# V accumulated in a turning bank over all 16 slots, and V and P turned in one bundle

## The chip, the cores and the metric

The kernel runs on one core of a Trainium2 chip. The metric is the device time of one execution in microseconds (us); lower is better. TensorE (PE in the rows) does matmuls and transposes, VectorE (DVE), ScalarE (ACT) and GpSimd (POOL) do the rest, SyncE (SP) issues the DMAs. The engines have their own instruction streams and meet on semaphores. Matmuls write to PSUM, eight banks of 128 x 512 float32.

## The reference, cut to what matters

Two inputs of 512 rows are normalised and go through a cross attention with 32 heads, each with a context of 1024 rows, and then through a small memory block with a gate.

```python
q = (layernorm(x) @ Wq); k = ctx @ Wk; v = ctx @ Wv          # (2, 512, 32, 128), (2, 1024, 32, 128)
score = q @ k.T / sqrt(128) + position_bias
score = where(mask, score, -inf)
probs = softmax(score)
x = x + tanh(g_xattn) * ((probs @ v) @ Wo)                    # summed over the heads
x = x + tanh(g_ffn) * memory_block(layernorm(x))              # the tail
```

In the mask only a narrow window of keys is open for each of the two inputs. The kernel finds the window at run time and takes the path `attend_tight`, which works on 192 keys for each of the two inputs (TK = 384 together, in three tiles of 128: TT = 3).

## The kernel before

All large products are made in a split form: each operand is a high part (written by ScalarE, a copy rounded to float32r) and a low part (VectorE: value less high part, helper `less`), and a product is three matmuls (high x high, high x low, low x high). One projection over the model width of 1024 is thus 8 x 3 = 24 matmuls.

The order of the work is written out by hand, per engine, in `head(g, first, last)`. `run_paired` (line 377) runs head 0, then a loop of six turns over five heads, then head 31. Work of three heads is interleaved on TensorE. Within `head(g)` (line 1878):

- Scores of head g, eight query tiles, in the two halves of `score_ps`; VectorE adds the bias and takes the row minimum (line 1222), ScalarE takes the exponential (line 2363).
- 16 slots, numbered by i. In each slot of a head g > 0 stands one output product of head g-1 (`out_p`, line 1809, three matmuls of 512 columns, in turn into `head_ps` and `proj_ps[1]`). VectorE adds it to y (`add_p`, line 1176), and `out_p` of slot i waits for the add of slot i-2. In slots 0 to 11 two of the 24 V matmuls of head g stand ahead of the output product (`v_mms`, line 1835, into `proj_ps[0]`). In the even slots 2 to 12 one more score stands between them. Head 0 has no output products; its V is made in the start, right after K and the first half of Q.
- VectorE's own queue in these slots: a score in each even slot, an add in each, and the split of the next K weight behind add 3 and of the next Q weight behind add 7 (lines 1242 to 1245), in every head but the last.
- V, which comes out transposed, is copied to `vT` by ScalarE (behind the exponential of tile 5, line 2391) and turned by three transposes into `turn_ps[0]` right behind slot 15; ScalarE and VectorE then split it (`v_all`).
- Four fills of 18 matmuls each make K and Q of head g+1 (`kq`). Behind the first fill P tiles 0 and 1 are turned (four transposes each, `turn_p`, into `turn_ps[0]` and `turn_ps[1]`) and split. Behind the second fill stand P x V of tile 0 (`pv`) and the turn of P tile 2; behind the fourth P x V of tiles 1 and 2.
- In the last head the fills are transposes of the tail (`turn`, line 1502) in place of K and Q. They use the two halves of `score_ps` and wait for loads that SP issues in `load_tail` (line 594), which begins with a wait for `v_ps` of the last head and then loads `wu_in`, and behind it the rest.

Behind head 31 come its 16 output products and the tail, `rest` (lines 986, 1605 and 2169). There VectorE works with few pauses.

## Time and profile before

| what | us |
|---|---|
| median of three runs (1404.14, 1409.5, 1410.3) | 1409.5 |
| the profiled execution: its own time | 1409.61 |
| the profiled execution: span from first to last instruction | 1407.4 |
| TensorE busy in the span | 1335.8 (95%) |
| VectorE busy | 912.2 (65%) |
| ScalarE busy | 493.7 (35%) |
| GpSimd busy | 201.6 (14%) |
| mean granted TensorE clock | 0.981 of full speed |
| matmuls | 6755 |

The profile is one execution. Busy time is what the records of an engine cover; the ends of matmuls are modelled and one matmul begins while the one before it ends, so on TensorE distances from start to start tell more than durations. Heads 0 to 31 fill the span from about 67 to 1278 us; one ordinary head takes 37.9 us.

### The profile page before, as it was taken

The numbers are of one execution on the slowest core, as the hardware profiler recorded it, in microseconds if no ns is written. First come the engines' busy times: TensorE is split into PE (matmuls) and PEld (weight loads), VectorE is DVE, ScalarE is ACT, GpSimd is POOL, SyncE is SP. The second block draws the span as 40 slices with busy tenths as digits, with TensorE's granted clock in tenths as the row PEclk, the third lists the DMA queues.
The fourth block names the chain that finished last, engine by engine and source line by source line (L and its number), as shares of the span: only waits on it lengthen the run. The fifth ranks groups of instructions, "written<-read, shape, count | busy, mean of one in ns | idle before, by whom it ended". The sixth has DMA issues, their size and how long they took to land.

```text
span 1407.4 us, 21916 instructions
## 1 busy us (share of the span) xinstructions
PE 1335.8 (95%) x6755; PEld 1107.5 (79%) x6755; DVE 912.2 (65%) x1790; ACT 493.7 (35%) x1074; POOL 201.6 (14%) x280
## 2 busy tenths in 40 slices
PE   2899999999999999999999999999999999997887
PEld 2788888888888888888888887888888888874554
DVE  6656666766666566666666666666656676667754
ACT  3343333333333333333333333333333333333242
POOL 0011111111111011111111111111111111101450
PEclk9999999999999999999999999999999999998987
DMA  8132222222222222222222222222222222230003
GB/s 255 31 89 82 79 82 83 70 75 76 83 83 77 64 77 68 80 80 84 76 76 69 81 82 82 78 65 73 72 79 83 83 69 81 68 94 18 1 1 122
DMA packets 149199, 108.07 MB, mean 77 GB/s; under 512 B 9938, under 2 KB 142036, under 8 KB 148948
## 3 DMA queue, kind: packets, MB, share of 16 engines
q1 hardware_dynamic: 149076, 106.48, 25.2%
q8 instruction: 72, 1.18, 0.4%
q14 instruction: 51, 0.42, 0.1%
HBM read 102.26 MB, written 4.19 MB: 76 GB/s over the span
## 4 chain that ended last, share of the span: by engine, by line
PE 85%; DVE 9%; issue 3%; ACT 1%; DMA 1%; DVEq 0%; SPq 0%; ACTq 0%
PE proj_ps L1489 43%; PE head_ps L1480 12%; PE proj_ps L1480 12%; PE score_ps L1480 5%; PE turn_ps L1475 4%; PE head_ps L1874 4%; DVE y L1182 2%; PE out_ps L1874 2%; DVE stats L868 1%; PE proj_ps L1543 1%; DVE probs_n L1222 1%; PE turn_ps L1480 1%; PE turn_ps L1566 1%; DVE probs L1182 1%; DVE hT L857 1%
## 5 line engine op out<-in xcount | busy, mean ns | idle before, releaser
L1489 PE MATMUL proj_ps<-xnT_p,wq 128*128 128x512 f32 x1536 | 365.5, 394 | 1.6 <-DVE xnT_p L857 1.6
L1489 PEld LDWEIGHTS proj_ps<-xnT_p,wq 128*128 128x128 f32 x1536 | 286.5, 189 | 60.0 <-DVE xnT_p L857 1.8
L783 POOL TENSOR_TENSOR bias_n<-bias_n,hide_n 128x192 f32<-128x192 f32 x256 | 158.8, 627 | 1093.6 <-DMA bias_n<-in_fside_Bx32xSxS_dram 1041.0
L2363 ACT ACTIVATE probs_n<-probs_n,row 128x192 f32<-128x192 f32 x256 | 116.9, 457 | 357.8 <-DVE row L1222 352.8
L1480 PE MATMUL head_ps<-wo,oT_p 128*128 128x512 f32 x768 | 233.0, 411 | 6.2 <-DVE probs L1182 3.5
L1480 PE MATMUL proj_ps<-wo,oT_p 128*128 128x512 f32 x768 | 225.9, 402 | 0.0
L1489 PE MATMUL proj_ps<-ctxT_n,wv 128*128 128x384 f32 x768 | 195.5, 338 | 0.0
L1489 PEld LDWEIGHTS proj_ps<-ctxT_n,wv 128*128 128x128 f32 x768 | 141.6, 188 | 30.3
L857 DVE TENSOR_TENSOR pT<-turn_ps,pT 128x512 fp32r<-128x512 f32 x96 | 63.4, 688 | 148.8 <-ACT pT L2088 148.8
L1480 PEld LDWEIGHTS proj_ps<-wo,oT_p 128*128 128x128 f32 x768 | 137.1, 188 | 28.0 <-DVE y L1182 15.3
L858 DVE SCALAR_TENSOR_TENSOR qT_p<-proj_ps,qT_p 128x512 fp32r<-128x512 f32 x64 | 44.3, 692 | 173.7 <-ACT qT_p L2088 173.6
L1489 PE MATMUL proj_ps<-ctxT_n,wk 128*128 128x384 f32 x768 | 153.1, 348 | 1.7 <-DVE ctxT_n L857 1.7
L1480 PEld LDWEIGHTS head_ps<-wo,oT_p 128*128 128x128 f32 x768 | 127.3, 190 | 34.2 <-DVE y L1182 16.1
L1489 PEld LDWEIGHTS proj_ps<-ctxT_n,wk 128*128 128x128 f32 x768 | 134.5, 193 | 2.0 <-DVE ctxT_n L857 2.0
L1480 PEld LDWEIGHTS score_ps<-kT_n,qT_p 128*128 128x128 f32 x768 | 117.7, 190 | 16.8 <-DVE row L1222 8.8
L1480 PE MATMUL score_ps<-kT_n,qT_p 128*128 128x192 f32 x768 | 118.0, 270 | 8.1 <-DVE row L1222 7.7
L2088 ACT ACTIVATE pT<-turn_ps 128x512 fp32r<-128x512 f32 x96 | 54.0, 597 | 188.6 <-PE turn_ps L1475 188.6
L1182 DVE SCALAR_TENSOR_TENSOR probs<-proj_ps,row,probs 128x512 f32<-128x512 f32 x128 | 95.7, 748 | 26.4 <-PE proj_ps L1480 26.4
L1182 DVE SCALAR_TENSOR_TENSOR probs<-head_ps,row,probs 128x512 f32<-128x512 f32 x128 | 95.7, 748 | 17.5 <-PE head_ps L1480 10.2
L2088 ACT ACTIVATE qT_p<-proj_ps 128x512 fp32r<-128x512 f32 x64 | 38.3, 598 | 196.2 <-PE proj_ps L1489 196.2
L1182 DVE SCALAR_TENSOR_TENSOR y<-proj_ps,row,y 128x512 f32<-128x512 f32 x128 | 95.7, 748 | 11.0 <-PE proj_ps L1480 9.7
L1182 DVE SCALAR_TENSOR_TENSOR y<-head_ps,row,y 128x512 f32<-128x512 f32 x128 | 95.9, 749 | 5.1 <-PE head_ps L1480 0.7
(201 smaller groups left out, 1365.5 us busy)
## 6 DMA issues: line engine op xcount, KB each, us to landing
bias_n<-in_fside_Bx32xSxS_dram SPq DMA_DIRECT2D x256, 96.0 KB, 2.4
raw<-in_L_xattn_Wk_dram SPq DMA_DIRECT2D x32, 512.0 KB, 4.0
raw<-in_L_xattn_Wq_dram SPq DMA_DIRECT2D x32, 512.0 KB, 4.0
raw<-in_L_xattn_Wv_dram SPq DMA_DIRECT2D x32, 512.0 KB, 4.2
raw<-in_L_xattn_Wo_dram SPq DMA_DIRECT2D x32, 512.0 KB, 3.4
probs<-in_x_dram SPq DMA_DIRECT2D x4, 512.0 KB, 7.7
y<-in_x_dram SPq DMA_DIRECT2D x1, 2048.0 KB, 10.8
out_dram<-probs SPq DMA_DIRECT2D x4, 512.0 KB, 2.7
```

The source lines that it names most:

```text
L783: nc.gpsimd.tensor_tensor(bias_n[:, n % 4, :], bias_n[:, n % 4, :], hide_n[:, n, :], ALU.add).then_inc(bias_masked, 1)
L857: return V.tensor_tensor(dst, src, hi.bitcast(F32), ALU.subtract)
L858: return V.scalar_tensor_tensor(out=dst, in0=src, scalar=scale, in1=hi.bitcast(F32), op0=ALU.mult, op1=ALU.subtract)
L868: did(V.bn_stats(stats[:, t, k, :], src[:, t, k * BANK:(k + 1) * BANK]), wait=(k == 1))
L1182: V.scalar_tensor_tensor(out=y_b[:, qt, cols], in0=OUT_PAIRED[i % 2][:, :], scalar=coef_p[:, b * QT + qt:b * QT + qt + 1], in1=y_b[:, qt, ...
L1222: V.tensor_tensor_reduce(probs_tile(t), score_half[t % 2][:, 0:KW], bias_n[:, t % 4, :], -1.0, NO_SCORE, ALU.add, ALU.min, negmax_p[:, t:t ...
L1475: last = pe.transpose(dst[:, n * P:(n + 1) * P], blk, ident[:])
L1480: mm = pe.matmul(dst, a, b, start=(n == 0), stop=(n == len(pairs) - 1))
L1489: return pe.matmul(dst[:, 0:cols.stop - cols.start], w[m][:, a, c * DH:(c + 1) * DH], src[:, b, c, cols], start=(n == 0), stop=(n == 3 * N ...
L1874: mm = pe.matmul(PV_BANKS[b][:, :], v_n[rows, a, n, :], pT[rows, n % 2, h, :], start=(n == b and (a, h) == PASSES[0]), stop=(n == b + 1 an ...
L2088: return A.activation(dst, src, ACT.Copy, scale=scale)
L2363: A.activation(probs_tile(t), probs_tile(t), ACT.Exp, bias=negmax_p[:, t:t + 1], scale=-1.0, accum_out=rowsum_p[:, t:t + 1]).then_inc(exp_ ...
```

## The change

V of head g is accumulated in `turn_ps[1]` instead of `proj_ps[0]`, and its 24 matmuls are dealt over all 16 slots, one and two in turn, in head 0 too, so that they leave the start. V is turned into the first half of `score_ps`. The turn of V and those of all three P tiles stand together behind the first fill (18 K matmuls of the next head), V first. P tile 2 is turned into the second half of `score_ps`. The wait of P's turn for V's split moves to the first P x V; V's turn waits for the scores of the head to be read. The copy to `vT` moves behind the last exponential. K of the next head no longer waits for `vT`, nor V for the split of Q. In the last head TensorE waits for the split of the first fill's four transposes ahead of V's turn, and for the split of all P tiles ahead of the second fill, as P and V now use the same halves of `score_ps` as the fills.

```diff
+        P_BANKS = [turn_ps[0], turn_ps[1], score_half[1]]
+        V_BANK_N, V_TURNED = turn_ps[1], score_half[0]
...
                 def v_all(g):
                     dve.wait_ge(v_hi, g + 1)
-                    less(v_n[:, LO, :, :].rearrange("p t d -> p (t d)"), turn_ps[0][:, 0:TK],
+                    less(v_n[:, LO, :, :].rearrange("p t d -> p (t d)"), V_TURNED[:, 0:TK],
                          v_n[:, HI, :, :].rearrange("p t d -> p (t d)")).then_inc(v_lo, 1)
 
                 def pT_tile(g, n):
                     dve.wait_ge(pT_hi, TT * g + n + 1)
-                    less(pT[:, n % 2, LO, :], turn_ps[n % 2][:, :], pT[:, n % 2, HI, :]).then_inc(pT_lo, 1)
+                    less(pT[:, n % 2, LO, :], P_BANKS[n][:, :], pT[:, n % 2, HI, :]).then_inc(pT_lo, 1)
...
-                    v_all(g)
                     make_coef_p(g)
...
                     fill(0)
+                    v_all(g)
                     pT_tile(g, 0)
                     pT_tile(g, 1)
-                    if not last:
+                    if last:
+                        pT_tile(g, 2)
+                    else:
                         weight("v", g + 1)
                     fill(1)
                     if not last:
                         kq(g + 1, 0)
-                    pT_tile(g, 2)
+                        pT_tile(g, 2)
                     weight("o", g)
...
-                def v_mms(g, ns, first=False):
+                def v_mms(g, ns):
                     if ns[0] == 0:
                         pe.wait_ge(weight_lo["v"], g + 1)
-                        pe.wait_ge(kq_lo, 1 if first else 3 * g + 3)
                     for n in ns:
-                        mm = project(proj_ps[0], "v", ctxT_n, slice(0, TK), n)
+                        mm = project(V_BANK_N, "v", ctxT_n, slice(0, TK), n)
...
+                def turn_v(g):
+                    pe.wait_ge(vT_sb, g + 1)
+                    pe.wait_ge(score_sb, T * g + T)
+                    turn_blocks(V_TURNED, [vT[:, k * P:(k + 1) * P] for k in range(TT)]).then_inc(v_turned, 1)
+
                 def turn_p(g, n):
 
                     if n == 0:
                         pe.wait_ge(exp_done, T * g + T)
-                        pe.wait_ge(v_lo, g + 1)
-                    if n >= 2:
-                        pe.wait_ge(pT_lo, TT * g + n - 1)
-                    turn_blocks(turn_ps[n % 2], [probs_block(n, qt) for qt in range(QT)]).then_inc(p_turned, 1)
+                    turn_blocks(P_BANKS[n], [probs_block(n, qt) for qt in range(QT)]).then_inc(p_turned, 1)
...
                     if n == 0:
                         pe.wait_ge(y_sb, 2 * YG * g)
+                        pe.wait_ge(v_lo, g + 1)
...
                     for i in range(2 * YG):
-                        if not first and i < 12:
-                            v_mms(g, range(2 * i, 2 * i + 2))
+                        v_mms(g, range(3 * (i // 2) + i % 2, 3 * (i // 2) + 1 + 2 * (i % 2)))
                         if i % 2 == 0 and 2 <= i < 2 * T - 2:
                             scores(i // 2 + 1)
                         if not first:
                             out_p(g - 1, i)
-
-                    pe.wait_ge(vT_sb, g + 1)
-                    pe.wait_ge(pT_lo, TT * g)
-                    turn_blocks(turn_ps[0], [vT[:, k * P:(k + 1) * P] for k in range(TT)]).then_inc(v_turned, 1)
...
-                            free = ((vT_sb, g + 1), (y_sb, 2 * YG * g), (kq_lo, 3 * g + 4))
+                            free = (None, (y_sb, 2 * YG * g), (kq_lo, 3 * g + 4))
...
                     fill(0)
-                    turn_p(g, 0)
-                    turn_p(g, 1)
+                    if last:
+                        pe.wait_ge(turned_hi, FILLS_PAIRED[0][-1] + 1)
+                        pe.wait_ge(turned_lo, splits(FILLS_PAIRED[0][-1] + 1))
+                    turn_v(g)
+                    for n in range(TT):
+                        turn_p(g, n)
+                    if last:
+                        pv(g, 0)
+                        pe.wait_ge(pT_lo, TT * H)
                     fill(1)
-                    pv(g, 0)
-                    turn_p(g, 2)
+                    if not last:
+                        pv(g, 0)
                     fill(2)
                     fill(3)
                     pv(g, 1)
...
-                free = (None, None, (vT_sb, 1))
+                free = (None, None, (kq_lo, 1))
...
-                v_mms(0, range(3 * NC), True)
...
                         if t == 2 and not last:
                             weight("q", g + 1, (kq_ps, 3 * g + 3))
-                        if t == 5 and not first:
-                            vT_all(g)
-                    v_all(g)
+                    vT_all(g)
...
                     fill(0)
+                    v_all(g)
                     pT_tile(g, 0)
                     pT_tile(g, 1)
-                    if not last:
+                    if last:
+                        pT_tile(g, 2)
+                    else:
                         weight("v", g + 1, (v_ps, g + 1))
...
-                vT_all(0)
```

## Rows read from the trace of the kernel before

**Rows 1.** The page, busy time of TensorE and one costly group.

```profile
PE 1335.8 (95%) x6755; PEld 1107.5 (79%) x6755; DVE 912.2 (65%) x1790; ACT 493.7 (35%) x1074; POOL 201.6 (14%) x280
...
L2088 ACT ACTIVATE pT<-turn_ps 128x512 fp32r<-128x512 f32 x96 | 54.0, 597 | 188.6 <-PE turn_ps L1475 188.6
```

**Rows 2.** Timeline of TensorE, ordinary head: start, duration, line, operation, idle before.

```profile
631.92 0.85 PE L1480 MATMUL head_ps<-wo,oT_p 128*128 128x512 f32 x3
...
635.39 0.86 PE L1480 MATMUL proj_ps<-wo,oT_p 128*128 128x512 f32 x3
...
636.74 0.88 PE L1480 MATMUL head_ps<-wo,oT_p 128*128 128x512 f32 x3
...
638.51 0.52 PE L1489 MATMUL proj_ps<-ctxT_n,wv 128*128 128x384 f32 x2
638.87 0.47 PE L1480 MATMUL score_ps<-kT_n,qT_p 128*128 128x192 f32 x3
639.18 0.94 PE L1480 MATMUL head_ps<-wo,oT_p 128*128 128x512 f32 x3
...
644.11 0.94 PE L1480 MATMUL head_ps<-wo,oT_p 128*128 128x512 f32 x3
...
647.99 0.96 PE L1480 MATMUL head_ps<-wo,oT_p 128*128 128x512 f32 x3
648.79 0.94 PE L1480 MATMUL proj_ps<-wo,oT_p 128*128 128x512 f32 x3
649.57 0.49 PE L1475 MATMUL turn_ps<-ident,vT 128*128 128x128 f32 x3
```

**Rows 3.** Timeline of VectorE, the same head: split of oT, adds 3, 4 and 12.

```profile
630.84 0.69 DVE L857 TENSOR_TENSOR oT_p<-head_ps,oT_p 128x512 fp32r<-128x512 f32 x1 [0.21 <-ACT oT_p L2088]
...
636.28 0.75 DVE L1182 SCALAR_TENSOR_TENSOR probs<-proj_ps,row,probs 128x512 f32<-128x512 f32 x1 [0.30 <-PE proj_ps L1480]
636.95 1.22 DVE L857 TENSOR_TENSOR wk<-raw,wk 128x1024 fp32r<-128x1024 f32 x1
...
638.36 0.74 DVE L1182 SCALAR_TENSOR_TENSOR probs<-head_ps,row,probs 128x512 f32<-128x512 f32 x1
...
647.18 0.75 DVE L1182 SCALAR_TENSOR_TENSOR y<-head_ps,row,y 128x512 f32<-128x512 f32 x1
```

**Rows 4.** Timeline of TensorE, third score of a head that begins a loop turn.

```profile
672.83 0.58 PE L1480 MATMUL score_ps<-kT_n,qT_p 128*128 128x192 f32 x3 [0.70 <-DVE row L1222]
```

**Rows 5.** Timeline of TensorE, the start and head 0.

```profile
47.22 4.35 PE L1489 MATMUL proj_ps<-ctxT_n,wv 128*128 128x384 f32 x24
...
74.06 1.59 PE L1480 MATMUL score_ps<-kT_n,qT_p 128*128 128x192 f32 x6 [2.50 <-DVE row L1222]
...
75.94 5.34 PE L1489 MATMUL proj_ps<-ctxT_n,wk 128*128 128x384 f32 x18
```

**Rows 6.** Timeline of VectorE, the start: two normalised tiles of the second half.

```profile
50.69 1.53 DVE L884 TENSOR_SCALAR xn_stage<-y,moments,token 128x1024 f32<-128x1024 f32 x2
```

**Rows 7.** Busy time by stretch: PE, PEld, DVE, ACT, POOL busy, granted clock, DMA share, GB/s.

```profile
60.00:63.00 3.00, 3.00 (x7) 2.42 (x8) 0.00 (x0) 0.00 (x0) 0.00 (x0) 0.50 0.00 0
```

**Rows 8.** Timeline of SP, the first load of the tail.

```profile
1256.50 0.34 SPq L597 DMA_DIRECT2D wu_in<-in_L_ffn_Wu_dram  x1
```

**Rows 9.** Timeline of TensorE, last head: O11, first turn of the tail, what follows.

```profile
1256.24 0.86 PE L1480 MATMUL proj_ps<-wo,oT_p 128*128 128x512 f32 x3
...
1261.93 1.06 PE L1519 MATMUL score_ps<-ident,wu_in 128*128 128x128 f32 x8 [0.90 <-DMA wu_in<-in_L_ffn_Wu_dram]
...
1265.06 1.04 PE L1475 MATMUL turn_ps<-ident,probs_n 128*128 128x128 f32 x8
1266.04 0.71 PE L1519 MATMUL score_ps<-ident,wq_in 64*128 64x64 f32 x8
...
1270.36 1.04 PE L1519 MATMUL score_ps<-ident,av_in 128*128 128x128 f32 x8
```

**Rows 10.** Timeline of VectorE, last head: splits of the tail's third and fourth turn.

```profile
1265.30 1.29 DVE L857 TENSOR_TENSOR wuT<-score_ps,wuT 128x512 fp32r<-128x512 f32 x2 [0.78 <-ACT wuT L2088]
```

More of the change, by code:

```diff
@@ L2368, in vT_all @@
                     act.wait_ge(v_turned, g)
-                    copy(vT[:, 0:TK], proj_ps[0][:, 0:TK]).then_inc(vT_sb, 1)
+                    copy(vT[:, 0:TK], V_BANK_N[:, 0:TK]).then_inc(vT_sb, 1)
                 def v_all(g):
@@ L2373, in v_all @@
                     act.wait_ge(pv_done, TT * g)
-                    copy(v_n[:, HI, :, :].rearrange("p t d -> p (t d)"), turn_ps[0][:, 0:TK]).then_inc(v_hi, 1)
+                    copy(v_n[:, HI, :, :].rearrange("p t d -> p (t d)"), V_TURNED[:, 0:TK]).then_inc(v_hi, 1)
                 def pT_tile(g, n):
@@ L2378, in pT_tile @@
                     act.wait_ge(pv_done, TT * g + max(n - 1, 0))
-                    copy(pT[:, n % 2, HI, :], turn_ps[n % 2][:, :]).then_inc(pT_hi, 1)
+                    copy(pT[:, n % 2, HI, :], P_BANKS[n][:, :]).then_inc(pT_hi, 1)
                 def head(g, first, last):
@@ L2406, in head @@
                         kq(g + 1, 0)
-                    pT_tile(g, 2)
+                        pT_tile(g, 2)
                     weight("o", g, (y_ps, 2 * YG * g))
```

## The prediction, made before the changed kernel was run

> **What bounds the kernel now.** I read the page's engine shares first: TensorE is busy for 95% of the span [rows 1]. But ends of matmuls are modelled, so a high share doesn't say that it never waits. So I went on to the timeline of TensorE for one ordinary head and took distances from start to start. In it, the head from 631 us, the output products are called O0 to O15 (groups of three matmuls, in turn to head_ps and proj_ps). TensorE is at its own speed where nothing holds it: a score group takes 0.31 (638.87 to 639.18), two V matmuls 0.36 (638.51 to 638.87; 0.35 below, 0.175 for one), and from O4 to 638.51, 1.77 less 0.35 for two V matmuls, leaves 0.71 for each of two output products [rows 2]. These are the terms of the sum.
>
> Then the timeline of VectorE beside it. It adds each output product to y, and a product may start only when the add two before it is done, because two banks alternate. Add 12 starts at 647.18 and O14 at 647.99, 0.81 later; O14 to O15 takes 0.80 and O15 to the turn of V 0.78, against 0.71 unhindered [rows 2, 3]. The last four slots hold no V matmul, and there VectorE sets the pace. The reader is to see that this isn't the only such place. Add 3 starts at 636.28, the weight split of K stands behind it (636.95), and add 4 starts only at 638.36; O6 follows at 639.18, 0.82 after add 4, the same distance [rows 2, 3]. So O6 is released by VectorE too, but TensorE arrives at just that time: from the score at 638.87 to O6 is 0.31, the group's own time. Two V matmuls in each slot hide this wait exactly. O10 (644.11) is the same behind the weight split of Q [rows 2].
>
> **Part 1: spreading V over 16 slots.** The work stays the same: 24 V matmuls, now 1 and 2 in turn instead of 2 in each of the first 12 slots. Only the waits move. Step by step for an ordinary head:
> - Before O3 stand 6 V matmuls instead of 8: 2 x 0.175 = 0.35 earlier. O0 itself waits for the split of oT, which ends at 630.84 + 0.69 = 631.53; TensorE would be there at 631.92 - 0.17 = 631.75 [rows 2, 3]. It holds, with 0.2 to spare. Bounds for this term: -0.35 to -0.17.
> - From O3 to O6 the chain is O3, add 3, weight split, score, add 4, O6 = 3.79 (635.39 to 639.18), none of it touched. From O7 to O10 it is the same chain with the Q weight, and O3 to O10 is 644.11 - 635.39 = 8.72 in all [rows 2]. After the change slots 4 to 10 hold 10 V matmuls instead of 14, but the interval stays 8.72: TensorE arrives at O6 and at O10 0.35 early each time, and waits. So the interval gives back nothing, and 4 x 0.175 = 0.70 of matmuls are pushed behind O10.
> - From O10 to the end of the slots before: 649.57 - 644.11 = 5.46, with 2 V matmuls and VectorE's brake [rows 2]. After: 6 output products at 0.71, one of them released late and 0.07 longer, 8 V matmuls at 0.175 and one score 0.31 = 6.04. Here V covers all waits: O14 comes 0.71 + 0.175 after O13, later than add 12 permits. This is +0.58.
> Sum for an ordinary head: -0.35 + 0.58 = +0.23, say +0.21 to +0.23. Seen as waits: 5.46 less the unhindered work in it (4.26 + 0.07 + 0.35 + 0.31 = 4.99) is 0.47, which is removed; 2 x 0.35 are opened at the weight splits. Bounds -0.1 (O6 and O10 each let through 0.15 earlier) to +0.45 (O0 held and single V matmuls 0.01 dearer). 25 heads x 0.21 = **+5.3**.
>
> At each new turn of the loop over five heads VectorE comes late, and TensorE waits 0.70 idle at the third score (672.83) [rows 4]. Five heads show it. There the 0.35 won ahead of O3 only lengthen this wait: +0.56 each, **+2.8**. The other 25 are heads 1 to 30 without these five.
>
> **Part 2: one bundle of turns.** V and the three P tiles are turned in one go behind 18 K matmuls. The number of transposes is the same (15 a head), and I price it at nothing. The copy of V to vT is now asked for at O15 and must be done when the 18 K matmuls are (3.2 us later); ScalarE has one exp and one copy in between, about 1. It is hidden; were it not, TensorE would wait for the rest. The wait for v_lo moves from the P turns to PV: ScalarE and VectorE do V before P now, 0.5 each, and 18 projection matmuls (1.05 + 2.8) lie between turn and PV. K of the next head no longer waits for vT. None of these were late before. Unknown is what a switch between transposes and matmuls costs; there are two fewer. I take 0; between -0.1 and +0.1 a head.
>
> **Part 3: head 0.** Its V matmuls leave the start (24 in 4.35 us at 47.22) [rows 5]. The gain there is nothing: the normalised rows of the second half that are turned next are written from 50.69 on, the first by 51.5 [rows 6], and V ended at 51.6. In head 0 the V matmuls fall between scores that wait for VectorE: before the scores at 74.06 TensorE sat idle for 2.50 [rows 5]. Sixteen fit ahead of that point; behind it stand two scores (0.6) and eight V matmuls (1.4), so K starts at 76.1 instead of 75.94. The 18 K matmuls took 5.34 there, 0.30 each, against 0.175: the clock was the lower one of its two levels (1.2 GHz). The same drop is in the stretch 60 to 63: granted clock 0.50 [rows 5, 7]. With V in the gaps the engine has hardly a pause before K, so I expect the full clock there: K then takes 3.2 and ends at 79.3 instead of 81.1, less the turns of V and of the third P tile that now follow it, 0.4 net of what they took elsewhere: **-1.4**. If the clock falls all the same: +1.4.
>
> The row of 60 to 63 shows the low clock after a stretch in which TensorE only transposed and paused [rows 7]. The Trainium skill, "TensorE: Matmul & The Clock Gate", Part 4: PE-mode transpose, says that transposes don't count as busy for the clock. By that rule the start loses its full clock earlier, as V no longer stands ahead of the transposes; the trace agrees as far as the row goes.
>
> Worked out from rows: of the 32 transposes there 16 are on the chain of splits. At the lower level 384 columns took 0.125 longer [rows 5], so 128 columns take 0.04, and 16 of them up to 0.7. Bounds 0 to +0.7; I take **+0.3**.
>
> **Part 4: the last head.** Here is the dearest step, and it isn't on TensorE. SP loads the first tensor of the tail (wu_in) when V is complete, and it is issued at 1256.50, 0.26 after the last V, which ends where O11 begins, at 1256.24 [rows 8, 9]. The first turn of the tail waits for this transfer and starts at 1261.93 [rows 9]. After the change V is complete only at O15. This head has no weight splits, so nothing stalls: O11 has 18 V matmuls ahead of it instead of 24 (1256.24 - 1.05 = 1255.2), and O15 follows 4.2 later (1.2 + 1.06 + 0.88 + 1.06) at 1259.4: V is complete 3.2 us later. Queued behind that wait on SP are all other loads of the tail; they have time, this one has none. The whole tail moves by **+3.2**.
> Next, the turns of V and P share the two score banks with the tail's own turns and so wait for all four of them to be split, at 1265.30 + 1.29 = 1266.6 [rows 10] (old times), where before P was turned at 1265.06 between them and the next tail turn came at 1266.04 [rows 9]. Then: turn V and P0 0.9, the copy of P0 0.6 by ScalarE [rows 1] (V's copy overlaps with the turn), split 0.7 [rows 3], PV 0.7, then the third tile's copy and split, 1.3 and some 0.3 of releases, and only then the next tail turn: 1271.1, 5.0 late. What it regains: PV and the third turn stood before 1270.36, about 1.2 [rows 9]. Net **+3.8**. The pause of 5 us ahead can put the clock on its lower level, which I price at 0.3 (0 to 1.2: 15 transposes and one PV at the lower level). VectorE's long chain to the end starts with these results and shifts with them; nothing hides it. Last head: **+7.3**, bounds 5.5 to 9.
>
> **Sum.** 5.3 + 2.8 - 1.4 + 0.3 + 7.3 = +14.3 against the profiled execution's 1409.6 us (span 1407.4); the median of the three runs is 1409.5. Forecast 1424.
>
> **Rivals.**
> A: the change gains. The last four slots give back 0.5 per head and the weight splits open no wait, because the releases at O6 and O10 aren't as tight as read. For it: at O6 and O10 the timeline shows no idle time of TensorE. Against: the distance of 0.81 or 0.82 from add to product is the same at O6 and at O14. Then 30 x -0.5 = -15, with -1.1 and +7.3: 1401. It decides where the releases come over 0.1 earlier than TensorE's new arrival. 0.08.
> B: both effects cancel in the ordinary heads (single V matmuls hide better than I think, the switches give 0.1 to 0.2): 0 in all heads 1 to 30, +7.3 - 1.1: 1416. 0.17.
> C: my forecast, 1418 to 1431. 0.65.
> D: the low clock also comes into head 0 and the last head in full, and single V matmuls cost 0.01 more each: 2.8 + 1.7 more, and 24 x 0.01 x 30 = 7: 1435. 0.10.
> That the spreading doesn't happen isn't possible: the order is written out.
>
> **Range.** 1414 to 1431 leaves out A, the lower part of B and most of D. What this measurement can tell from no change is about 0.5%, 7 us: slower is over 1416.5. C and D are slower, B lies within it but for a third above the bound, A is mostly faster, and 0.04 at C's lower edge falls short of it: faster 0.07, same 0.16, slower 0.77.
>
> **What would show it.** O12 to O15 without VectorE's brake; a TensorE wait at O6 and O10 for y, with O3 to O10 still 8.7; ordinary heads 0.2 longer; the load of wu_in about 3.2 later after the last O0, and 7 us more from that head to the end. If O3 to O10 becomes shorter than 8.5, the chain of adds isn't what I read, and A is right.

## The result, and the profile after the change

The changed kernel takes 1426.77 us (median of 4 runs, 1425.8 to 1428.76) beside 1409.9 for the kernel before (4 runs, 1404.14 to 1411.32). The ratio is 1.0129, its 95% interval 1.0099 to 1.0159: slower by 1.0 to 1.6%. The profiled execution took 1426.84, its span is 1425.0 and its mean granted clock 0.972 (before: 1409.61, 1407.4, 0.981).

The page of the changed kernel answers to [rows 1]:

```profile
PE 1345.1 (94%) x6755; PEld 1118.9 (79%) x6755; DVE 906.3 (64%) x1790; ACT 494.5 (35%) x1074; POOL 196.2 (14%) x280
```

The same 6755 matmuls, and TensorE's share of the span fell although its busy time rose by 9.3. The page can't say where, so I cut both spans at two points that every head has, the first output product (O0) of head 1 and that of head 31. First the kernel before, its timeline of TensorE (start, duration, line, operation), with the first half of Q, the second half, the first scores, O0 of head 1 and O0 of head 31:

```profile
41.74 5.64 PE L1489 MATMUL proj_ps<-xnT_p,wq 128*128 128x512 f32 x24
...
67.05 0.81 PE L1480 MATMUL score_ps<-kT_n,qT_p 128*128 128x192 f32 x6
...
97.94 0.85 PE L1480 MATMUL head_ps<-wo,oT_p 128*128 128x512 f32 x3
...
1243.06 0.85 PE L1480 MATMUL head_ps<-wo,oT_p 128*128 128x512 f32 x3
```

The same timeline of the changed kernel, with the turns of the start and K of head 0 besides (the last bracket is the idle time before, and what ended it):

```profile
40.26 5.64 PE L1494 MATMUL proj_ps<-xnT_p,wq 128*128 128x512 f32 x24
50.15 1.94 PE L1480 MATMUL turn_ps<-ident,xn_stage 128*128 128x128 f32 x8 [4.25 <-DVE xn_stage L887]
...
59.72 8.56 PE L1494 MATMUL proj_ps<-xnT_p,wq 128*128 128x512 f32 x24 [1.41 <-DVE xnT_p L860]
68.12 0.81 PE L1485 MATMUL score_ps<-kT_n,qT_p 128*128 128x192 f32 x6
...
77.33 3.30 PE L1494 MATMUL proj_ps<-ctxT_n,wk 128*128 128x384 f32 x18
...
97.39 0.88 PE L1485 MATMUL head_ps<-wo,oT_p 128*128 128x512 f32 x3
...
1248.82 0.86 PE L1485 MATMUL head_ps<-wo,oT_p 128*128 128x512 f32 x3
```

| stretch, us | before | after | change | predicted |
|---|---|---|---|---|
| start of the span to O0 of head 1 | 97.94 | 97.39 | -0.55 | -1.1 |
| O0 of head 1 to O0 of head 31 (30 heads) | 1145.12 | 1151.43 | +6.31 | +8.1 |
| O0 of head 31 to the end | 164.34 | 176.18 | +11.84 | +7.3 |
| span | 1407.4 | 1425.0 | +17.6 | +14.3 |

**An ordinary head after the change.** Timeline of TensorE; it answers to [rows 2] (O0 to O15 are the head's 16 output products, its slots). In order: O0, O3, the score ahead of O6, O6, O10, O14, and K of the next head, which begins where the slots end:

```profile
634.09 0.86 PE L1485 MATMUL head_ps<-wo,oT_p 128*128 128x512 f32 x3
...
637.39 0.86 PE L1485 MATMUL proj_ps<-wo,oT_p 128*128 128x512 f32 x3
...
640.51 0.57 PE L1485 MATMUL score_ps<-kT_n,qT_p 128*128 128x192 f32 x3
641.16 0.95 PE L1485 MATMUL head_ps<-wo,oT_p 128*128 128x512 f32 x3
...
646.07 0.96 PE L1485 MATMUL head_ps<-wo,oT_p 128*128 128x512 f32 x3
...
650.35 0.85 PE L1485 MATMUL head_ps<-wo,oT_p 128*128 128x512 f32 x3
...
652.08 3.32 PE L1494 MATMUL proj_ps<-ctxT_n,wk 128*128 128x384 f32 x18
```

VectorE in the same head, adds 3, 4 and 12; it answers to [rows 3]:

```profile
638.28 0.75 DVE L1185 SCALAR_TENSOR_TENSOR probs<-proj_ps,row,probs 128x512 f32<-128x512 f32 x1 [0.29 <-PE proj_ps L1485]
...
640.36 0.75 DVE L1185 SCALAR_TENSOR_TENSOR probs<-head_ps,row,probs 128x512 f32<-128x512 f32 x1
...
649.32 0.75 DVE L1185 SCALAR_TENSOR_TENSOR y<-head_ps,row,y 128x512 f32<-128x512 f32 x1 [0.18 <-PE head_ps L1485]
```

Two distances tell the story. O6 still stands 0.80 behind the start of add 4 (640.36 to 641.16), the least distance, as before, though TensorE's score ahead of it began 0.65 earlier, not 0.31: here it waits 0.34, and no bracket shows it, because the modelled end of the score covers it. At O14 it is the other way: 1.03 behind add 12 instead of 0.81, so VectorE no longer holds it. O3 to O10 is 8.68 (8.72 before), O10 to the end of the slots 6.01 (5.46 before). The end is the turn of V before and K of the next head after.

At a new turn of the loop the third score waits longer; it answers to [rows 4], where the idle time was 0.70:

```profile
675.42 0.58 PE L1485 MATMUL score_ps<-kT_n,qT_p 128*128 128x192 f32 x3 [1.14 <-DVE row L1225]
```

**The last head.** SyncE's issue of wu_in, then TensorE: O15, the first turn of the tail, the turn of wq, and the first output product of head 31. They answer to [rows 8, 9]:

```profile
1265.58 0.34 SPq L600 DMA_DIRECT2D wu_in<-in_L_ffn_Wu_dram  x1
```

```profile
1265.32 0.86 PE L1485 MATMUL proj_ps<-wo,oT_p 128*128 128x512 f32 x3
1271.12 1.94 PE L1524 MATMUL score_ps<-ident,wu_in 128*128 128x128 f32 x8 [4.95 <-DMA wu_in<-in_L_ffn_Wu_dram]
...
1282.96 0.71 PE L1524 MATMUL score_ps<-ident,wq_in 64*128 64x64 f32 x8 [1.47 <-DVE pT L860]
...
1295.54 0.96 PE L1485 MATMUL head_ps<-wo,oT_p 128*128 128x512 f32 x3 [0.29 <-DVE oT_p L860]
```

TensorE sits idle for 4.95 until the load has landed; before it was 0.90. Then it turns 8 blocks in 1.94 where 1.06 was enough before, because the granted clock is low, as the windows of the changed kernel show (bounds, length, busy time of the engines, and behind them the clock as a share of full speed):

```profile
1270.00:1275.00 5.00, 3.32 (x15) 2.81 (x16) 1.38 (x2) 1.43 (x3) 0.00 (x0) 0.57 0.79 186
1275.00:1280.00 5.00, 3.54 (x17) 3.17 (x16) 2.51 (x4) 2.39 (x5) 0.00 (x0) 0.50 0.77 184
```

### The profile page after: what moved, and what is told of

It reads as the page before. It is cut to its first block, busy times and chain, and to the rows that moved or that the text cites. A ratio compares the mean times of both kernels' runs of the same rounds, so it can differ in the third digit from the quotient of the medians.

```text
span 1425.0 us, 21822 instructions
## 1 busy us (share of the span) xinstructions
PE 1345.1 (94%) x6755; PEld 1118.9 (79%) x6755; DVE 906.3 (64%) x1790; ACT 494.5 (35%) x1074; POOL 196.2 (14%) x280
## 4 chain that ended last, share of the span: by engine, by line
PE 77%; DVE 13%; issue 7%; ACT 1%; DMA 1%; DVEq 1%; SPq 0%; ACTq 0%
PE proj_ps L1494 34%; PE head_ps L1485 11%; PE proj_ps L1485 10%; PE turn_ps L1494 6%; PE head_ps L1881 4%; PE score_ps L1485 3%; PE turn_ps L1480 2%; DVE probs L1185 2%; PE score_ps L1480 2%; DVE y L1185 2%; PE out_ps L1881 2%; DVE probs_n L1225 2%; DVE stats L871 1%; DVE wk L860 1%; DVE wq L860 1%
## 5 line engine op out<-in xcount | busy, mean ns | idle before, releaser
L786 POOL TENSOR_TENSOR bias_n<-bias_n,hide_n 128x192 f32<-128x192 f32 x256 | 153.4, 606 | 1104.3 <-DMA bias_n<-in_fside_Bx32xSxS_dram 1053.2
L1485 PE MATMUL proj_ps<-wo,oT_p 128*128 128x512 f32 x768 | 220.7, 395 | 0.0
L1494 PE MATMUL turn_ps<-ctxT_n,wv 128*128 128x384 f32 x768 | 217.1, 339 | 0.0
L1494 PEld LDWEIGHTS turn_ps<-ctxT_n,wv 128*128 128x128 f32 x768 | 143.6, 188 | 31.0
L1485 PEld LDWEIGHTS head_ps<-wo,oT_p 128*128 128x128 f32 x768 | 128.9, 190 | 35.5 <-DVE probs L1185 12.4
L1485 PEld LDWEIGHTS proj_ps<-wo,oT_p 128*128 128x128 f32 x768 | 141.8, 188 | 13.1
L1494 PE MATMUL proj_ps<-ctxT_n,wk 128*128 128x384 f32 x768 | 146.9, 339 | 1.7 <-DVE ctxT_n L860 1.7
L1485 PEld LDWEIGHTS score_ps<-kT_n,qT_p 128*128 128x128 f32 x768 | 112.6, 189 | 30.8 <-DVE row L1225 20.6
L1485 PE MATMUL score_ps<-kT_n,qT_p 128*128 128x192 f32 x768 | 123.8, 276 | 6.7 <-DVE row L1225 6.2
L1225 DVE CUSTOM_DVE_ANT_0 probs_n<-score_ps,bias_n 128x192 f32<-128x192 f32 x256 | 89.2, 349 | 1.8 <-POOL bias_n L786 1.7
L860 DVE TENSOR_TENSOR v_n<-score_ps,v_n 128x384 fp32r<-128x384 f32 x32 | 17.9, 558 | 83.6 <-ACT v_n L2096 83.6
```

The source lines that it names most:

```text
L786: nc.gpsimd.tensor_tensor(bias_n[:, n % 4, :], bias_n[:, n % 4, :], hide_n[:, n, :], ALU.add).then_inc(bias_masked, 1)
L860: return V.tensor_tensor(dst, src, hi.bitcast(F32), ALU.subtract)
L1225: V.tensor_tensor_reduce(probs_tile(t), score_half[t % 2][:, 0:KW], bias_n[:, t % 4, :], -1.0, NO_SCORE, ALU.add, ALU.min, negmax_p[:, t:t ...
L1485: mm = pe.matmul(dst, a, b, start=(n == 0), stop=(n == len(pairs) - 1))
L1494: return pe.matmul(dst[:, 0:cols.stop - cols.start], w[m][:, a, c * DH:(c + 1) * DH], src[:, b, c, cols], start=(n == 0), stop=(n == 3 * N ...
```

## The experiments

Every kernel is the changed kernel with one edit or a few. The table sets them side by side, cut at the same points (the last three columns, from one profiled execution each). All were timed against the kernel before on the same chip.

| kernel | median, us | ratio to before [95%] | start to O0(1) | 30 heads | last head to end |
|---|---|---|---|---|---|
| changed | 1426.77 | 1.0129 [1.0099, 1.0159] | 97.39 | 1151.43 | 176.18 |
| e1_two_per_slot | 1413.87 | 1.0033 [1.002, 1.0045] | 95.03 | 1142.61 | 172.96 |
| e2_dealt_to_waits | 1406.81 | 0.9975 [0.9961, 0.9989] | 96.06 | 1130.69 | 177.45 |
| e3_load_not_behind_v | 1419.13 | 1.0073 [1.0047, 1.0099] | 94.08 | 1151.30 | 171.32 |
| e4_turns_ahead_of_fill | 1419.77 | 1.0077 [1.005, 1.0104] | 96.03 | 1151.32 | 170.95 |
| e5_combined | 1400.51 | 0.9935 [0.991, 0.996] | 96.06 | 1130.36 | 171.98 |
| e6_q_split_last | 1412.7 | 1.0019 [1.0004, 1.0034] | 98.35 | 1139.25 | 176.40 |
| e7_fill_the_wait | 1427.84 | 1.0143 [1.0115, 1.0172] | 94.55 | 1151.42 | 178.03 |
| e8_first_v_in_start | 1428.47 | 1.0135 [1.0111, 1.016] | 99.13 | 1151.25 | 176.42 |
| e9_last_head_as_before | 1414.33 | 1.0037 [1.0014, 1.0059] | 94.09 | 1151.88 | 163.13 |
| e10_deal_and_old_last_head | 1395.56 | 0.99 [0.9877, 0.9923] | 94.50 | 1130.26 | 165.34 |

A first thing to see in it: the column of the start runs from 94.08 to 98.35 in kernels with the same start (all but e8). A reader who took e3's 7.6 for the price of its load would be wrong by some 3. The middle column repeats to 0.7 where nothing was changed in it. The profiled executions of e9 and e10 (1411.1 and 1392.11) lie some 3 under their medians, that of e6 (1416.09) some 3 above.

### The pace of the heads: e1, e2, e6

**e1_two_per_slot** undoes the spreading and keeps everything else of the change.

```diff
-                        v_mms(g, range(3 * (i // 2) + i % 2, 3 * (i // 2) + 1 + 2 * (i % 2)))
+                        deal = ((1, 2) * 8) if first else ((2,) * 12 + (0,) * 4)
+                        if deal[i]:
+                            v_mms(g, range(sum(deal[:i]), sum(deal[:i + 1])))
```

> The changed kernel, but V in heads 1 to 31 is dealt as before: two matmuls in each of slots 0 to 11. Head 0 keeps its new deal. Theory (VectorE's adds behind the weight splits and in the last slots set the pace): the ordinary head goes back from 38.07 to 37.92 us, a head that begins a loop turn from 39.9 to 39.4, and the last head's load of wu_in comes 3.2 us earlier, as V is complete at slot 11. Sum against the changed kernel's 1426.8: 25 x 0.15 + 5 x 0.5 + 3.2 = 9.5 less, 1417. Rival (the spread itself saves time and the bundle of turns costs it): ordinary heads become longer than 38.07, by up to 0.5, and the time is 1426 or more.

Measured 1413.87. Timeline of TensorE of this kernel, O10 and K of an ordinary head:

```profile
639.99 0.95 PE L1485 MATMUL head_ps<-wo,oT_p 128*128 128x512 f32 x3
...
645.43 3.31 PE L1494 MATMUL proj_ps<-ctxT_n,wk 128*128 128x384 f32 x18
```

O10 to K is 5.44 (5.46 before, up to the turn of V): VectorE's pace in the last slots is back, and the head is shorter all the same. The 30 heads take 1142.61, 8.8 less than in the changed kernel and 2.5 less than in the kernel before. So the spreading costs 8.8, and the rest of the change (banks, one bundle of turns) saves 2.5 in 30 heads. The time lay 3 under what was expected. By its one profile it lay 5 under: 2.4 in the start, 2.6 in the heads, where I had expected 6.2 instead of 8.8.

The last head came out at the 3.2 that was expected, but not by the load alone. With V complete at slot 11 the first turn of the tail stands 18.88 behind O0 of head 31 (22.30 in the changed kernel), and the turn of wq 9.56 behind that (11.84), at a granted clock of 1.00 from 1250 to 1265. That is 5.7, and 2.6 of it was given back behind the last head (first output product of head 31 to the end 132.04 instead of 129.46).

**e2_dealt_to_waits** keeps 16 slots and puts the matmuls where TensorE waits for the weight splits.

```diff
-                        v_mms(g, range(3 * (i // 2) + i % 2, 3 * (i // 2) + 1 + 2 * (i % 2)))
+                        deal = ((1, 2) * 8) if first else ((1, 1, 1, 1, 2, 2, 2, 1, 2, 2, 2, 1, 1, 2, 1, 2))
+                        if deal[i]:
+                            v_mms(g, range(sum(deal[:i]), sum(deal[:i + 1])))
```

> The changed kernel with V in heads 1 to 31 dealt by the waits: 1 1 1 1, 2 2 2, 1, 2 2 2, 1, 1 2 1 2 matmuls in slots 0 to 15 (two in each slot between a weight split and the product that it delays, one elsewhere, six in the last four). Theory: O3 to O6 and O7 to O10 stay as long as they are (3.8 us, VectorE's chain), but hold six V matmuls each instead of four, so four matmuls fewer stand elsewhere: an ordinary head gets 4 x 0.175 = 0.70 shorter than 38.07, 37.4; a head that begins a loop turn 0.35 shorter than 39.9. Sum 25 x 0.70 + 5 x 0.35 = 19 less: 1408. Last head nearly as in the changed kernel. Rival (TensorE's own time sets the head, the waits seen at O6 and O10 are only shifted): 38.0 to 38.1, time 1425 to 1427.

Measured 1406.81, under the kernel before. Its timeline of TensorE, O3, O10 and K of an ordinary head:

```profile
136.38 0.86 PE L1485 MATMUL proj_ps<-wo,oT_p 128*128 128x512 f32 x3
...
144.92 0.95 PE L1485 MATMUL head_ps<-wo,oT_p 128*128 128x512 f32 x3
...
150.74 3.32 PE L1494 MATMUL proj_ps<-ctxT_n,wk 128*128 128x384 f32 x18
```

O3 to O10 takes 8.54 (8.68), although the ten V matmuls of slots 4 to 10 have become thirteen: this time is VectorE's, and matmuls inside it are free. The three come from the slots in which TensorE sets the pace: two from ahead of O3 (2 x 0.175 = 0.35) and one from behind O10 (5.82 instead of 6.01). The 30 heads take 20.7 less than in the changed kernel, 0.69 each.

**e6_q_split_last** takes away the wait at O10 from its other end: VectorE splits the next Q weight behind add 15.

```diff
-                        if not last and i == 7:
-                            weight("q", g + 1)
                     make_coef_p(g)
+                    if not last:
+                        weight("q", g + 1)
```

> The changed kernel, with VectorE's split of the next Q weight moved from behind add 7 to behind add 15. My theory says that O10 of every ordinary head waits for the chain O7, add 7, weight split (1.22), add 8, and that V taken out of the slots before it only lengthens this wait by 0.35. Without the split there the wait goes: the ordinary head becomes 0.35 shorter (38.07 to 37.7), O7 to O10 falls below 4.5 from 4.91, and with 30 heads the time is about 1416 to 1417. In heads at a new loop turn as much or less. The split then stands ahead of the split of V behind the turns, 18 K matmuls (3.2 us) away, so I expect it to cost nothing. Rival (the releases at O10 come from something else, such as the bank or the score): no change, 1426 to 1427. Second rival (the 1.22 us delay v_lo and P's split, and P x V or the next head waits): slower than 1427.

Measured 1412.7, a little better than expected. TensorE, O6, O10 and K of an ordinary head:

```profile
636.50 0.97 PE L1485 MATMUL head_ps<-wo,oT_p 128*128 128x512 f32 x3
...
641.08 0.88 PE L1485 MATMUL head_ps<-wo,oT_p 128*128 128x512 f32 x3
...
647.01 3.31 PE L1494 MATMUL proj_ps<-ctxT_n,wk 128*128 128x384 f32 x18
```

O6 to O10 falls from 4.91 to 4.58 and O10 to K from 6.01 to 5.93; O6 to O10 has no split in it now. The head is 0.41 shorter (12.2 in 30 heads), and the split costs nothing in its new place. Both rivals fall: the wait at O10 is the weight split in VectorE's queue. For O6 the same was not tried; e2, which covers both, is what speaks for it.

### The last head: e3, e4, e5, e7, e9

**e3_load_not_behind_v** lets SyncE load wu_in without its wait for V.

```diff
                 when(kq_ps, 3 * H)
-                when(v_ps, H)
```

> The changed kernel without SP's wait for V ahead of the loads of the tail (it still waits for K and Q of the last head, whose input wu_in overwrites; V's input lies elsewhere). Theory: wu_in is issued right behind the last bias and Wo loads and lands before slot 15 ends, so the first turn of the tail starts 5 us earlier, at the end of slot 15, and TensorE has no pause of 5 us, so its clock stays on the upper level through the turns of V and P and the first P x V, which saves 2 to 2.5 more. Sum: 7 to 8 less, 1419. Rival (the order of the turns in the last head costs the time, not the load): at most 1 to 2 less, as the splits only wait elsewhere: 1425.

Measured 1419.13. TensorE: the first turn of the tail and that of wq:

```profile
1262.58 1.03 PE L1523 MATMUL score_ps<-ident,wu_in 128*128 128x128 f32 x8
...
1272.28 0.71 PE L1523 MATMUL score_ps<-ident,wq_in 64*128 64x64 f32 x8 [1.47 <-DVE pT L859]
```

The first turn comes without a wait. From it to the turn of wq it is 9.70, where the changed kernel needs 11.84 for the same work with the same releasers (1271.12 to 1282.96). The windows name the difference: the granted clock is 1.00 here from 1260 to 1270, and 0.57 and 0.50 there. That is 2.1 for the clock alone. The stretch from O0 of head 31 to the end is 4.9 shorter; the remaining 3.3 of the 8.3 between the two spans lie in the start. So the 7 to 8 that I had expected was there at the turn of wq (5.1 less for the wait, 2.1 for the clock), but 2.4 of it was given back behind the last head. That the median shows 7.6 all the same is in part chance.

**e4_turns_ahead_of_fill** puts V and P, their splits and the first P x V ahead of the tail's four turns, on all three engines (TensorE's part is shown).

```diff
-                    fill(0)
-                    if last:
-                        pe.wait_ge(turned_hi, FILLS_PAIRED[0][-1] + 1)
-                        pe.wait_ge(turned_lo, splits(FILLS_PAIRED[0][-1] + 1))
+                    if not last:
+                        fill(0)
                     turn_v(g)
                     for n in range(TT):
                         turn_p(g, n)
                     if last:
                         pv(g, 0)
                         pe.wait_ge(pT_lo, TT * H)
+                        fill(0)
```

> The changed kernel, but in the last head V and P are turned and split, and the first P x V is done, ahead of the tail's first fill, in the time in which TensorE waits for wu_in; the first fill then waits for the split of P. The load stays behind V. Theory (the turns' place behind the fill costs about 7 us in the last head): the turn of wq_in comes about 6.5 us earlier, the time is 1420. Rival (only the late load and the clock count): 1425 or more.

Measured 1419.77. TensorE, the tail's first turn and that of wq:

```profile
1269.67 1.09 PE L1526 MATMUL score_ps<-ident,wu_in 128*128 128x128 f32 x8 [1.47 <-DVE pT L860]
...
1274.27 1.11 PE L1526 MATMUL score_ps<-ident,wq_in 64*128 64x64 f32 x8 [0.56 <-DVE wuT L860]
```

The turns now fill the wait for the load. The turn of wq stands 26.9 behind O0 of this head (1247.35), as in e3 (26.9 behind 1245.38), and not 34.1 as in the changed kernel.

**e5_combined** has e2's deal, e3's load and e4's order together.

> The changed kernel with three edits together: the V matmuls dealt to where TensorE would otherwise wait (1 1 1 1 2 2 2 1 2 2 2 1 1 2 1 2 per slot in heads 1 to 31), SyncE's load of wu_in no longer behind the last head's V, and in the last head the turns of V and P and the first P x V ahead of the tail's four turns. My theory has three separate terms, which add up: the deal alone was worth 20.0 us against the changed kernel (1426.8 to 1406.8), the load 7.7, the turns 7.1. If they add: 1426.8 - 20.0 - 7.7 - 7.1 = 1392. The last two overlap in part, since with the turns moved ahead there are 3.2 us of other work before the first tail turn: an early load can then bring back little of what it brought alone, or nothing. Then 1400 at most. Theory: 1392 to 1397. Rival (load and turns are the same 7 us, seen twice): 1399 to 1401.

Measured 1400.51, which is the rival's number and not the theory's. TensorE, the tail's first turn and that of wq:

```profile
1248.75 1.09 PE L1525 MATMUL score_ps<-ident,wu_in 128*128 128x128 f32 x8 [1.47 <-DVE pT L859]
...
1253.28 1.11 PE L1525 MATMUL score_ps<-ident,wq_in 64*128 64x64 f32 x8 [0.56 <-DVE wuT L859]
```

The wait ahead of the first turn is the same 1.47 as in e4 and has the same releaser, the split of P's third tile out of the bank that this turn needs. The load, issued long before, isn't what ends last. Again 26.9 to the turn of wq (1253.28 - 1226.42). So the load and the order of the turns are two ways to the same 7.2.

**e7_fill_the_wait** asks what of the last head is the clock: 24 matmuls that nobody reads stand in the wait for wu_in, in addition to all the work of the kernel.

```diff
+                    if last:
+                        for n in range(3 * NC):
+                            project(proj_ps[0], "v", ctxT_n, slice(0, TK), n)
                     fill(0)
```

> The changed kernel with 24 more V matmuls in the last head, ahead of the tail's first turn: they write to a bank that is free and that nobody reads, so they are pure filler in the 5 us in which TensorE waits for wu_in, at 0.175 each 4.2 us. What it tests is the clock: in the changed kernel the granted clock fell from 1.00 to 0.57 and 0.50 in the 10 us behind that wait, and 8 transposes took 1.9 instead of 1.06. If the pause brings the lower level, the filler keeps it at 1.00 and the last head regains what I left out of my sum: 12 tail and 15 P and V transposes 0.1 each and one P x V 0.6, about 3 us: 1423.5 to 1425. Rival (the clock falls since transposes come in place of matmuls, whatever stands in the wait): 1426.5 to 1427.5, the level falls some us later than in the changed kernel.

Measured 1427.84: the gain didn't come. TensorE, the filler, the first turn, that of wq, and the two windows:

```profile
1263.17 4.33 PE L1494 MATMUL proj_ps<-ctxT_n,wv 128*128 128x384 f32 x24
1269.65 1.53 PE L1524 MATMUL score_ps<-ident,wu_in 128*128 128x128 f32 x8 [2.16 <-DMA wu_in<-in_L_ffn_Wu_dram]
...
1279.94 0.85 PE L1524 MATMUL score_ps<-ident,wq_in 64*128 64x64 f32 x8 [1.47 <-DVE pT L860]
```

```profile
1270.00:1275.00 5.00, 3.12 (x15) 2.21 (x13) 2.73 (x4) 2.39 (x4) 0.00 (x0) 0.66 0.85 244
1275.00:1280.00 5.00, 2.85 (x19) 2.17 (x19) 2.56 (x5) 2.12 (x4) 0.00 (x0) 1.00 0.50 70
```

The filler worked in part: first turn to the turn of wq 10.29 instead of 11.84, and a clock of 1.00 in the second window. But the first window is at 0.66, and the load was waited for 1.4 longer behind its issue (6.9 from 1262.74 instead of 5.5 from 1265.58), with an edit that touches no DMA. The two cancel. A pause of 2.16 was left ahead of the first turn, so this run doesn't decide between the two theories. The trace of e4 says more. There the longest wait of TensorE between the last V and the second turn of wu_in is 1.47, and the clock fell all the same; its window:

```profile
1270.00:1275.00 5.00, 3.47 (x22) 2.83 (x21) 2.61 (x4) 2.28 (x4) 0.00 (x0) 0.62 0.78 246
```

So a pause of 5 isn't needed for the lower level. What set it stays open.

**e9_last_head_as_before** is the cleanest cut: heads 0 to 30 changed, head 31 in its former form on all engines. TensorE's part:

```diff
+                        if last:
+                            if i < 12:
+                                v_mms(g, range(2 * i, 2 * i + 2), V_OLD)
+                        else:
                             v_mms(g, range(3 * (i // 2) + i % 2, 3 * (i // 2) + 1 + 2 * (i % 2)))
...
+                    if last:
+                        pe.wait_ge(vT_sb, g + 1)
+                        pe.wait_ge(pT_lo, TT * g)
+                        turn_blocks(V_TURNED_OLD, [vT[:, k * P:(k + 1) * P] for k in range(TT)]).then_inc(v_turned, 1)
...
                     fill(0)
+                    if last:
+                        turn_p(g, 0, P_OLD)
+                        turn_p(g, 1, P_OLD)
...
                     fill(1)
+                    pv(g, 0)
+                    if last:
+                        turn_p(g, 2, P_OLD)
```

> The changed kernel in heads 0 to 30; head 31 alone as in the kernel before: its V two per slot in slots 0 to 11 in the former bank, turned right behind slot 15, P turned in two banks between the tail's turns, wu_in loaded when that V is complete. This measures the last head by itself. By the profiles it lost 11.8 us from its first output product to the end of the kernel, not the 7.3 of my sum. Theory: 1426.8 - 11.8 = 1415. In the profile the first output product of this head to its first turn of wu_in 18.9, to the turn of wq 23.0, to the first output product of head 31 35.4, and a clock of 1.00 between. Rival (part of the 11.8 is the chance of clock levels in the tail, and the move itself costs the 7.3 I gave it): 1419.5.

Measured 1414.33. TensorE, the first turn of the tail and that of wq:

```profile
1264.72 1.06 PE L1528 MATMUL score_ps<-ident,wu_in 128*128 128x128 f32 x8 [0.78 <-DMA wu_in<-in_L_ffn_Wu_dram]
...
1268.83 0.70 PE L1528 MATMUL score_ps<-ident,wq_in 64*128 64x64 f32 x8
```

12.4 less by the medians, 13.1 by the last column of the table. The last head's new form costs 12 to 13 us (11.8 between the profiles of the changed kernel and the kernel before), not 7.3. First turn to the turn of wq is 4.11, as before [rows 9], against 9.70 in e3.

**e10_deal_and_old_last_head** is e9 with e2's deal in heads 1 to 30.

> The last kernel, and in heads 1 to 30 the V matmuls dealt to where TensorE would otherwise wait (1 1 1 1 2 2 2 1 2 2 2 1 1 2 1 2). If the deal (-0.70 in each of the 25 ordinary heads, about -0.6 in the five at a loop turn, 30 heads, -20.5) and the last head (-11.8) are independent: 1426.8 - 20.5 - 11.8 = 1394.5. That beats the kernel before by 15. Rival (the gains share a cause, as those of the early load and of the early turns did): 1400 or more.

Measured 1395.56, 1% under the kernel before (0.9877 to 0.9923): the effects of the heads and of the last head are independent. It is the fastest of all versions: 30 heads at 37.68 us each (1130.26 / 30; before 38.17), and 165.34 behind.

### The start: e8

**e8_first_v_in_start** puts V of head 0 back behind K and the first half of Q.

```diff
                 for n in range(3 * NC, 6 * NC):
                     kq(0, n, free)
+                v_mms(0, range(3 * NC), proj_ps[0])
                 for k in range(14, 22):
                     start_group(k)
```

> The changed kernel with V of head 0 alone back in the start, behind K and the first half of Q, into its former bank; heads 1 to 31 as in the changed kernel. By my sum the move gave 1.4 us in head 0 (K x18 at the higher clock level, which the changed kernel's trace shows: 3.30 instead of 5.34) and cost 0.3 in the start: undoing it would cost 1.1, 1428. What the trace of the changed kernel shows is that the start lost more than that: its second half of Q ran at the lower level (8.56 instead of 7.22), the first P x V came at 85.91 against 85.80. So undoing gives about nothing: 1426.5 to 1427. Rival (the loss of the start is from something else, such as code loading, and head 0's gain is real): 1428 or more.

Measured 1428.47: by the time alone the rival's number, but as a ratio 1.0135 against 1.0129 for the changed kernel, which is no difference. The profile decides. TensorE, the first half of Q, the last turns of the start, the second half:

```profile
41.86 5.64 PE L1494 MATMUL proj_ps<-xnT_p,wq 128*128 128x512 f32 x24
...
57.45 1.94 PE L1480 MATMUL score_ps<-ident,xn_stage 128*128 128x128 f32 x8 [0.85 <-DVE xn_stage L887]
60.80 8.63 PE L1494 MATMUL proj_ps<-xnT_p,wq 128*128 128x512 f32 x24 [1.41 <-DVE xnT_p L860]
```

From the first half of Q to O0 of head 1 it is 57.27 here (99.13 - 41.86) and 57.13 in the changed kernel (97.39 - 40.26), both with the second half of Q at some 8.6. The 1.7 by which the first column is longer is when the first half of Q begins. Between these two V's place is worth 0.1: with V in head 0 the time up to the first scores is 0.45 longer (27.86 against 27.41), and from there to O0 of head 1 it is 0.6 shorter (29.27 against 29.86).

## Why the prediction held, and which of its steps did not

The forecast was 1424 and the measured time 1426.77, inside the range; it is slower for the reasons given. By stretches the forecast missed by +0.55 in the start, -1.8 in the heads and +4.5 from the last head on. That the total missed by only 3 is in part luck: a gain in the heads that I had put at nothing, and a start at an early moment, hide part of what the last head lost.

**Part 1 held step by step.** The three terms were -0.35, 0 and +0.58. Measured: O0 to O3 3.30 instead of 3.47 and one V matmul less ahead of O0, together -0.35; O3 to O10 8.68 instead of 8.72; O10 to the end of the slots 6.01 instead of 5.46, +0.55. In this one head that is +0.16. The cleaner measure is e1, which differs by the deal alone: its ordinary head takes 37.86 in the mean, the changed kernel's 38.07 (from first P x V to first P x V), +0.21 as forecast. e1, e2 and e6 show the mechanism from three sides. Rival A falls: it needed the weight splits to open no wait. So does B, which wanted single V matmuls and switches to bring the ordinary head back to what it was; it is 0.14 longer (37.93 before).

**Heads at a loop turn** came at +0.53 each (39.38 to 39.91 in the mean of five, from first P x V to first P x V) against +0.56. Against e1 (39.23) it is +0.68.

**Part 2**, priced at nothing, is a small gain in e1: 2.5 in 30 heads or 0.08 a head, within the bound of 0.1. The 30 heads together gave +6.3 instead of +8.1: +8.8 for the spreading, where I had +8.1, and -2.5 for the bundle, where I had nothing.

**Part 3, head 0** held: K of head 0 took 3.30 instead of 5.34 [rows 5], and the first scores to O0 of head 1 29.27 (97.39 - 68.12) instead of 30.89, -1.6 against -1.4. In all ten kernels with V in head 0's slots K of head 0 takes 3.3; in e8 it takes 4.69. **The start** is the first step that missed. That TensorE would wait for the normalised rows all the same was right: 9.89 from the first half of Q to the first turn, 9.91 before. But I priced the clock at 0.3, with 0.7 as the bound, and from the first half of Q to the first scores it is 27.86 instead of 25.31, +2.55. Windows of the changed kernel, then of the kernel before:

```profile
47.00:49.00 2.00, 0.00 (x0) 0.00 (x0) 1.56 (x8) 0.78 (x2) 0.00 (x0) 0.93 0.00 0
49.00:51.60 2.60, 1.45 (x7) 1.48 (x8) 2.60 (x4) 0.32 (x1) 0.00 (x0) 0.50 0.00 0
51.60:60.00 8.40, 6.34 (x28) 5.22 (x27) 6.91 (x10) 4.46 (x8) 2.07 (x4) 0.50 0.00 0
```

```profile
51.60:60.00 8.40, 4.08 (x33) 3.46 (x33) 8.09 (x12) 4.73 (x9) 2.52 (x4) 0.99 0.00 0
```

With V gone TensorE paused for 4.25, and its clock went to the lower level (1.2 GHz) some 10 us earlier, in that pause. All 32 transposes ran there, which delayed the second half of Q by 1.2 (19.46 behind the first half instead of 18.25). My 0.3 was too small for this alone: I had scaled the price of a transpose by its columns to 0.04, and from start to start it is 0.10 longer (8 of them in 1.73 instead of 0.90). The Trainium skill, "TensorE: Matmul & The Clock Gate", Part 4: PE-mode transpose, says that transposes don't count as busy for the clock. The direction agrees: without the V matmuls ahead of them the lower level came sooner, and in e8, with V back, three of the four groups took 1.04 to 1.06 again and only the last 1.94. But the first fall isn't theirs: the clock was down before the first transpose started (50.15), as the windows show (in e3 and e9 it went down later, behind the first eight). Whether the transposes then kept it down, the trace doesn't tell, and it shows those of the kernel before at 0.99 for over 8 us.

More of the second half itself ran at the lower level too (8.56 instead of 7.22), which I hadn't counted. These 1.3 belong to this execution more than to the change. Of the ten kernels with this start eight have the 19.46 (19.45 to 19.47; e3 and e9 18.96), but the second half takes 5.74 to 8.61 in them, and in five of the ten the whole stretch is shorter than before (24.57 to 25.07).

In the total the start hardly shows, since the first half of Q began 1.48 earlier: the 24 K matmuls ahead of it took 4.46 instead of 5.99, at a granted clock of 1.00 instead of 0.64 (35 to 38 us). No edit stands there. It began at 40.16 to 40.27 in nine of the ten kernels with this start, at 42.42 in e6, and at 41.86 in e8. I count it as luck, but these runs don't show what sets it.

**Part 4, the last head,** is the step that missed most: +11.84 instead of +7.3. By its terms:

| term | predicted | measured | from |
|---|---|---|---|
| load of wu_in later | +3.2 | +3.4 | O0 of head 31 to the first turn, 18.87 to 22.30 |
| turns of V and P behind the fill | +5.0 | +5.6 | first turn to turn of wq, 4.11 before, 9.70 in e3 |
| regained behind it | -1.2 | +0.2 | turn of wq to the first output product, 12.43 to 12.58 |
| lower clock | +0.3 | +2.1 | the same stretch in the changed kernel, 11.84, less e3's 9.70 |
| from there to the end | 0 | +0.5 | 128.93 to 129.46 |

The two waits were read rightly, and their sizes missed by 0.2 and 0.6. What failed is "which I price at 0.3" and the 1.2 regained: between 1285 and 1295 the clock is at 0.50 and 0.54, so what was saved by the work that no longer stood there was lost again at half speed. This is read from the windows and not tested by itself. In e9, whose granted clock is 1.00 in all windows from 1250 to 1280, the stretch from the turn of wq to the first output product takes 11.4 with that work in it; the kernel before, at 0.67 from 1275 to 1280, needs 12.43. Rival D had the low clock in the last head at 1.7, on top of the 0.3; I gave it 0.10 as part of a larger mishap, when the rows already showed a pause of 5 us coming. Its other part, single V matmuls that cost 0.01 more, didn't come.

My sum also took the load and the turns for a series. They are one only as the change has ordered them: e3, e4 and e5 show that taking away either gives all 7.2, since the turns fit into the wait.

## What to carry to other kernels

Before work is spread over slots, mark in the timeline the intervals whose length another engine's queue sets (here O3 to O10, with two weight splits in it). Work inside them is free and work taken out of them is not saved: it must be paid where TensorE sets the pace. Beside two per slot in e1 (37.86 an ordinary head) the same 24 matmuls over 16 slots cost +0.21 dealt evenly and -0.49 dealt by those intervals (37.37 in e2).

An edit for the steady loop has to be costed in the first and the last turn too: two thirds of this loss lay in the last head. Look there for a load or another engine that waits for what is moved, and for buffers that the next phase already uses.

Compare kernels by stretches, not by totals, when a few us matter: stages that weren't touched moved by over 4 us here.

## What the runs showed of the hardware that I had not expected

The same start, instruction for instruction, ran the second half of Q in 5.74 to 8.61: 5.74 in e1 and e7, 5.78 in e3, e9 and e10, 7.25 in e2 and e4, 7.36 in e5, 8.56 in the changed kernel, 8.61 in e6. It depends on how long the granted clock stays at 0.50 behind the transposes. The edits of these kernels lie many us later. This is between programs, one execution each. What sets the return to full speed isn't shown by these runs.

The stretch behind the last head (first output product of head 31 to the end) takes 128.90 to 132.34 with no edit in it: 128.93 before, 129.46 in the changed kernel, 132.34 in e4. Here too the windows at 0.5 stand in different places. It is 128.90 to 130.08 in six of the twelve kernels and 131.51 to 132.34 in the other six, e3 among them. So 2.4 of the 7.2 that e3 won by the turn of wq was given back behind it.

From the issue of wu_in to the first turn, where that turn waited for the load, it took 5.1 to 5.5 in eight kernels and 6.9 in e7, though only TensorE's work beside it had changed. That is one execution, and its cause isn't shown.
